# A routing pipeline that is one iteration shorter, and fewer unread products behind it

## The edit

The heads of a sequence are read out of the bank in the iteration that ends them, and their norm, the residual and the statistics of the second norm follow within one iteration of VectorE; the second root is taken one iteration sooner, between the two scatters of another sequence. Turning, logits, choice and ranks come one iteration earlier; the scatters stay in theirs. The loop has 23 iterations in place of 24. The 27 unread products of the tail's iterations are taken out, twelve at its end stay, and the value products of the second attention (`attn_values(0)`) move from the end of the tail to its first iteration.

```diff
-        LAST = NB + 8
+        LAST = NB + 7
...
             for i in range(LAST):
+
                 if 2 <= i < NB + 2:
                     head_rms(i - 2)
-                if 3 <= i < NB + 3:
-                    norm2(i - 3)
                 if 7 <= i < NB + 7:
-                    scatter(i - 7)
+                    scatter(i - 7, 0)
+                if 2 <= i < NB + 2:
+                    norm2(i - 2)
+                if 7 <= i < NB + 7:
+                    scatter(i - 7, 1)
...
             for i in range(LAST):
-                if 2 <= i < NB + 2:
-                    heads_from_psum(i - 2)
                 if i < NB:
                     decays(2 * i)
                 if i + 1 < NB:
                     query_blocks(2 * i + 2)
                 if i < NB:
                     decays(2 * i + 1)
-                if 4 <= i < NB + 4:
-                    copy_xn2T(i - 4)
+                if 1 <= i < NB + 1:
+                    heads_from_psum(i - 1)
+                if 3 <= i < NB + 3:
+                    copy_xn2T(i - 3)
...
-                if NB + 1 <= i <= NB + 2:
-                    ffn_weight(i - NB - 1)
+                if i == NB + 1:
+                    ffn_weight(0)
+                    copy_vT(0)
+                if i == NB + 2:
+                    ffn_weight(1)
...
             ffn_weight(5)
-            copy_vT(0)
```

On TensorE:

```diff
-                if 5 <= i < NB + 5:
-                    logits(i - 5)
-                if i % 2 == 1 and 7 <= i < NB + 7:
-                    ranks((i - 7) // 2)
+                if 4 <= i < NB + 4:
+                    logits(i - 4)
+                if i % 2 == 0 and 6 <= i < NB + 6:
+                    ranks((i - 6) // 2)
...
-                if NB < i < NB + 4:
-                    keep_warm(4, 3)
-                if 4 <= i < NB + 4:
-                    turn_xn2(i - 4)
-                if NB < i < NB + 6:
-                    keep_warm(3, 3)
+                if i == NB:
+                    attn_values(0)
+                if 3 <= i < NB + 3:
+                    turn_xn2(i - 3)
...
             weight(5)
-            attn_values(0)
             pe.wait_ge(xn2T_copied, NB)
             keep_warm(12)
```

More of the change, by code:

```diff
@@ L470, in norm2, with scatter @@
                                    ALU.pow).then_inc(rstd2_ready, 1)
-            def scatter(b):
+            def scatter(b, k):
                 pool.wait_ge(dest_ready, b // 2 + 1)
[L475 to L480, removed]
+                pool.indirect_dma_start(
+                    out=slots_dram[:, :],
+                    out_offset=bass.IndirectOffsetOnAxis(ap=dest[:, b, k:k + 1], axis=0),
+                    in_=xn2[:, b % 8, :], in_offset=None,
+                    bounds_check=SLOTS - 1, oob_is_err=False).then_inc(scattered[b % 8], 16)
             for i in range(LAST):
@@ L1147, in _ @@
             for i in range(LAST):
[L1149 to L1153, removed]
+                now = 2 <= i < NB + 2
+                route = i % 2 == 1 and 5 <= i < NB + 5
+                place = i % 2 == 0 and 6 <= i < NB + 6
+                jr, jp = (i - 5) // 2, (i - 6) // 2
                 if 0 < 2 * i - 1 < 2 * NB:
                     weigh(2 * i - 1)
-                if 4 <= i < NB + 4:
[L1157 to L1160, removed]
+                if now:
                     sum_squares(i - 2)
-                if route:
-                    largest(jr)
-                if one:
                     den_1(i - 2)
[L1166 to L1170, removed]
                     den_2(i - 2)
@@ L1173, in _ @@
                     query_blocks(2 * i + 3, (0, 1))
-                if one:
+                if now:
                     den_3(i - 2)
-                if two:
-                    add_heads(i - 3)
+                if route:
+                    add_router_bias(jr)
+                if now:
+                    mean_square(i - 2)
+                if 3 <= i < NB + 3:
+                    norm2(i - 3)
+                if route:
+                    largest(jr)
+                if place:
+                    rank_1(jp)
+                if i < NB:
+                    weigh(2 * i)
+                if route:
+                    largest_at(jr)
+                if place:
+                    rank_2(jp)
+                if i + 1 < NB:
+                    query_blocks(2 * i + 3, (2,))
                 if route:
                     chosen_no(jr)
[L1180 to L1183, removed]
+                if place:
+                    slot_1(jp)
+                if i + 1 < NB:
+                    query_blocks(2 * i + 3, (3,))
                 if route:
                     chosen_mask(jr)
-                if two:
-                    stats2(i - 3)
                 if place:
-                    rank_1(jp)
-                if i + 1 < NB:
-                    query_blocks(2 * i + 3, (2, 3))
+                    slot_2(jp)
+                if now:
+                    scale_heads(i - 2)
                 if route:
                     both_masks(jr)
[L1194 to L1197, removed]
+                if now:
+                    add_heads(i - 2)
                 if route:
                     seen_1(jr)
[L1200 to L1203, removed]
+                if now:
+                    stats2(i - 2)
                 if route:
                     seen_2(jr)
-                if place:
-                    slot_2(jp)
+                if now:
+                    aggr2(i - 2)
+                    var2(i - 2)
                 if 2 <= i < 2 + NL // 2:
```

## The computation

```python
h = C / (normalizer + EPS) @ v                       # each head
h = h * rsqrt(mean(square(h), -1) + 1e-06)           # head norm
x = x + h                                            # residual
xf = layernorm(x)                                    # second norm
logits = xf @ gate_w + gate_b
topk_p, topk_i = top_k(softmax(logits), 2)
rank = cumsum(mask, axis=0)                          # place of a token in its expert
slot = where(mask & (rank <= C), rank - 1, C)        # C = 320
xin = x_pad[idx]                                     # the rows of each expert
h = relu(einsum('ecd,edh->ech', xin, w1) + b1)
```

## The kernel as it stood

| | us |
|---|---|
| time, median of 3 runs (lowest to highest) | 461.16 (460.91 to 463.29) |
| the profiled execution, its time | 461.6 |
| the profiled execution, its span in the trace | 459.2 |
| PE (TensorE products) busy | 417.8, 91% of the span |
| DVE (VectorE) busy | 354.4, 77% |
| ACT (ScalarE) busy | 278.8, 61% |
| POOL (GpSimd) busy | 182.1, 40% |
| mean granted TensorE clock | 0.957 of full speed |

### Its profile

How to read it: one execution, slowest core, us unless ns; L and a number is a source line. 1 busy time by engine, 2 the same in 40 slices (tenths; PEclk the granted TensorE clock), 3 DMA queues, 4 the chain that set the end, 5 groups by cost and what they waited for, 6 DMA issues and landing times.

```text
span 459.2 us, 8268 instructions
## 1 busy us (share of the span) xinstructions
PE 417.8 (91%) x2505; PEld 336.6 (73%) x2505; DVE 354.4 (77%) x1168; ACT 278.8 (61%) x687; POOL 182.1 (40%) x189
## 2 busy tenths in 40 slices
PE   5969999999999999999999999888888789899994
PEld 1536667777645699999999998366776678879773
DVE  6764899999867386766757774269998799889885
ACT  1558788888313556756756663336776387778670
POOL 5210336777886000000000000588876367466520
PEclk9988999999856999999999999979999999999999
DMA  8996050111000425546365430221100000000014
GB/s 267 330 355 219 8 183 25 48 47 40 28 31 18 150 93 176 186 136 216 131 198 163 142 102 29 86 78 46 36 16 1 1 1 1 0 0 0 2 44 138
DMA packets 34135, 43.32 MB, mean 94 GB/s; under 512 B 4802, under 2 KB 28990, under 8 KB 34096
## 3 DMA queue, kind: packets, MB, share of 16 engines
q1 hardware_dynamic: 28768, 34.94, 23.8%
q0 software_dynamic: 3728, 7.86, 5.1%
q10 hardware_dynamic: 1600, 0.05, 0.2%
HBM read 34.46 MB, written 11.53 MB: 100 GB/s over the span
## 4 chain that ended last, share of the span: by engine, by line
PE 40%; DVE 17%; POOL 13%; issue 12%; SPq 8%; ACT 7%; DMA 2%; DVEq 0%; POOLq 0%; ACTq 0%
POOL gath L499 6%; PE bank L1515 5%; PE bank L1743 5%; PE bank L1744 4%; PE bank L1745 4%; DVE w_lo L1142 3%; SPq L346 3%; PE bank L1762 2%; PE bank L1763 2%; PE bank L1761 2%; POOL small L464 2%; POOL rstd L516 2%; PE bank L1612 2%; SPq L342 2%; PE bank L1903 2%
## 5 line engine op out<-in xcount | busy, mean ns | idle before, releaser
L499 POOL DMA_INDIRECT gath<-experts_dram,dest x32 | 34.0, 1063 | 149.1 <-DMA experts_dram<-y_sb 141.2
L1612 PEld LDWEIGHTS bank<-v_aug,scratch 128*128 128x128 f32 x256 | 32.8, 191 | 17.1 <-DVE scratch L948 8.9
L464 POOL TENSOR_TENSOR small<-small,mhalf 128x8 f32<-128x8 f32 x16 | 26.7, 1666 | 43.9 <-DVE small L1037 43.8
L1743 PE MATMUL bank<-xT_hi,w_hi 128*128 128x320 f32 x128 | 41.0, 320 | 2.1 <-issue 1.1
L726 ACT ACTIVATE h_ring<-bank,b_cur 128x320 f32<-128x320 f32 x64 | 32.9, 528 | 13.1 <-PE bank L1745 11.8
L510 POOL TENSOR_TENSOR hg_lo<-xnT,hg_hi 128x512 fp32r<-128x512 f32 x24 | 31.1, 1301 | 23.5 <-ACT hg_hi L765 23.5
L1761 PE MATMUL bank<-h_hi,w_hi 128*128 128x320 f32 x128 | 40.3, 315 | 0.0
L1763 PE MATMUL bank<-h_lo,w_hi 128*128 128x320 f32 x128 | 39.5, 309 | 0.0
L1745 PE MATMUL bank<-xT_hi,w_lo 128*128 128x320 f32 x128 | 39.5, 309 | 0.0
L1744 PE MATMUL bank<-xT_lo,w_hi 128*128 128x320 f32 x128 | 39.5, 309 | 0.0
L1762 PE MATMUL bank<-h_hi,w_lo 128*128 128x320 f32 x128 | 39.5, 309 | 0.0
(11 more groups left out here) (215 smaller groups left out, 1272.4 us busy)
## 6 DMA issues: line engine op xcount, KB each, us to landing
w_raw<-in_L_ffn_w SPq DMA_DIRECT2D x16, 1024.0 KB, 5.6
slots_dram<-zero_row POOLq DMA_DIRECT2D x1, 2560.0 KB, 14.6
ctxT<-in_ctx_T SPq DMA_DIRECT2D x4, 512.0 KB, 8.9
ctx_tok<-in_ctx SPq DMA_DIRECT2D x4, 512.0 KB, 10.8
xin<-slots_dram SPq DMA_DIRECT2D x8, 256.0 KB, 5.1
experts_dram<-y_sb SPq DMA_DIRECT2D x8, 256.0 KB, 4.7
xres<-in_x SPq DMA_DIRECT2D x3, 512.0 KB, 6.4
wraw<-in_qweights_T SPq DMA_DIRECT2D x6, 256.0 KB
```

The lines of the kernel that those rows point to most:

```text
L464: pool.tensor_tensor(small[:, 4 + b % 2, :], small[:, 2 + b % 2, :], mhalf[:, 0:NH], ALU.pow).then_inc(rms_ready, 1)
L499: pool.indirect_dma_start(out=gath[:, b % 4, k, :], out_offset=None, in_=experts_dram[:, :], in_offset=bass.IndirectOffsetOnAxis(ap=dest[: ...
L1612: ins = mm(bank[4 + b % 2][:, hh * HA:(hh + 1) * HA], cmat[:, u % 2, h, :], v_aug[:, b % 2, hh, :], start=True, stop=True)
L1743: mm(dst, w1_hi[:, c, fs], xT_hi[:, c, :], start=(c == 0), stop=False)
```

## Forecast, written ahead of the run

It took TensorE and VectorE as full in the loop, and GpSimd's and TensorE's paths as bounding the tail. A 3.0 us tail gain less 0.7 us for the clock gave net 2.3 us: 458.8 us, range 455.3 to 462.0.

## Measured

Run time went up by 2.4%.

The changed kernel takes 473.84 us (median of four runs, 471.41 to 475.58) against 462.23 us for the kernel before: ratio 1.0245, 95% interval 1.0181 to 1.0310. The forecast was 458.8 us. The profiled execution took 474.81 us (span 473.1 us, mean clock 0.939). In the table, a weighing is VectorE's product of an accumulation bank with the weights of half a sequence, two of them in an iteration; the last one ends the attention.

The account below looks back on a forecast made before the run.

Parts of the forecast that it names:

- The loop's period stays at about 5.5 us: Attention loop: TensorE and VectorE are both full, the change adds and removes no work, so the period stays about 5.5 us.
- a chain of dependent VectorE steps: Rival, attention loop: head norm behind a root adds 0.3 us in 16 iterations; with slow first expert 464 us; no own chance.
- The tail's 3.0 us: Tail after the attention loop: GpSimd's path of roots and scatters, keeping its 18 scatters, shortens by 3.0 us.
- a wait for slots on GpSimd: Tail, late scatters: ranks come one iteration sooner, so the 1.77 us wait falls to the usual 0.30, winning 1.5 us.
- a root that moves ahead: Tail, GpSimd: one root of about 0.5 us moves ahead of the stretch of roots and scatters.
- a wait ahead of a head root: GpSimd, at the start of the tail's stretch: the earlier mean square can fill the 1.03 us wait.
- Both paths end together and both have to shorten: Tail: GpSimd's path to the experts' rows (turned at 154.04 us) and TensorE's (154.2 us) must both shorten.
- The step that the value products, moved forward, leave TensorE's path for nothing: Tail, TensorE: 27 unread products (up to 12.7 us) go and the value products move forward, so that path falls away.
- The clock: Start of the experts: TensorE idles before the rows land; first expert may begin at half clock, losing 0.5 to 2 us, likeliest 0.7.

Follow-up runs that it names:

- run 1168: Not a run label: "run" is a verb here; the kernel before and the changed kernel each execute 1168 VectorE instructions.

## Looking back

### Why the prediction was wrong

The main cause is VectorE's order in the attention loop. That engine paces the loop, and the change places steps that need one another back to back on it: the same instructions, of about the same durations, but each starts 0.03 to 0.04 us behind the end of the step ahead, where an independent one starts about 0.08 us before it. With this order alone, put into the kernel before with its longer pipeline and its own tail, the kernel took 471.21 us against 463.00, ratio 1.0181; the whole change costs 1.0245. The last weighing of the attention, which ends the loop, came 7.4 us later in that run, and 8.6 us later in the changed kernel. Of the 7.4 us, 1.5 are longer query blocks (VectorE's scaling of the queries of one head) that the change does not have, so by this run the order stands for about 5.9 of the 8.6 us.

- **"The loop's period stays at about 5.5 us": this is the step that failed.** The forecast read PE (TensorE) at 6.00 and DVE (VectorE) at 5.88 of 6.00 us as full, and concluded that a change that adds no work leaves the period alone. But a full engine is the one on which order counts. In the ten iterations in which the routing to the experts ran before the change too, the steady period went from 5.44 to 5.93 us, 5.0 us in all. In the three just before them the period went from 5.2 to 6.5 us on average, 3.8 us in all. In two of these there is no choice of experts yet whose steps could stand between the dependent ones, and VectorE waits 0.45 us for the head root, GpSimd's root for the head norm; in the third the choice of experts now begins. TensorE, which had idled for 1.00 us up to 56.34 us, has a stretch at half clock there (0.50 from 58 to 60 us). Together that is the 8.6 us (0.1 us had been won ahead of these iterations). The forecast had named a chain of dependent VectorE steps as its rival, at 0.3 us more in each of 16 iterations and 464 us in all: the mechanism was right and the size too low.
- **The tail's 3.0 us: the change gained 1.2, and where the 3.0 came out, it was in part luck.** The forecast added up a wait for slots on GpSimd (1.5 us), a root that moves ahead (0.5) and a wait ahead of a head root (1.0). From the last weighing to the first turn of the experts' rows it was 35.7 us before and 34.5 us after. With the value products of the second attention put back to the end, and the unread products of constants still out, it was 32.5 us, a gain of 3.2 us. There the wait for slots had gone from 1.77 to 0.30 us as forecast, and one root fewer was left behind the last weighing. But one scatter fewer was left as well (15 for 16), three waits of 0.50 to 0.51 us ahead of roots of the second norm stood there that the forecast did not have (before: one of 0.27), and the wait of 1.03 us ahead of a head root, which the forecast counted as won, lay before the last weighing, outside of this stretch.
- **"Both paths end together and both have to shorten" failed too.** With the unread products back as well, and the value products at the end, the same stretch took 30.9 us, a gain of 4.8 us, and TensorE was done 3.3 us before the rows could be turned. The clock was 1.00 from 136 to 156 us there, and 0.50 from 132 to 156 us with the unread products out. So TensorE's path did not have to shorten, and taking the 27 products out won nothing: the kernel took 469.55 us with them and 469.05 without.
- **The step that the value products, moved forward, leave TensorE's path for nothing failed.** They took 5.38 us in front of the turn of a normed row, and VectorE waited 1.98 us for the logits behind it, GpSimd 1.89 us for the mean square behind that. With the value products at the end the kernel took 469.05 us, ratio 1.0134 in place of 1.0245. In the kernel before, with its longer pipeline, the same new tail cost nothing: 463.68 us, ratio 1.0022. There the clock was still 1.00 and the products took 3.68 us, and GpSimd waited at most 0.41 us behind them.
- **The clock: right in kind, too small.** The forecast took off 0.7 us as the likeliest loss, and 2 at most, for a first expert at half clock. From the first turn of the rows to the last activation of the experts it was 123.9 us before, 127.2 us after and 123.9 us with the value products late, where the clock was 1.00 when the experts began: a loss of 3.3 us.
- The rest of the profiled difference, 3.2 us behind the experts, is not shown to come from the change: from the last activation of the experts to the last output the same code took 177.1 to 180.5 us over the profiled executions of these kernels. In that of the changed kernel the clock was 0.83 from 370 to 390 us, where it was 1.00 before. In the medians the loss is 11.6 us, not 13.2.

The Trainium skill, "VectorE: DVE Perf Modes", section "Rules for kernel authors", says of chained VectorE operations to minimise their count and not the semaphores. The traces here differ: both kernels run 1168 VectorE instructions, and the period of the loop went from 5.44 to 5.93 us with another order of them.

What stays open is how the 3.8 us lost in the three iterations before the full routing divide between the order, the wait for the root, the earlier routing and the clock: VectorE's order with the long pipeline lost 1.9 us there, and no run took the rest apart. The wait for the root in the changed kernel (start, length, engine, line, operation, idle before):

```profile
59.50 0.43 DVE L1046 TENSOR_TENSOR work<-work,small 128x256 f32<-128x256 f32 x1 [0.45 <-POOL small L464]
```

And its stretch at half clock (busy time of PE, PEld, DVE, ACT and POOL, clock, DMA):

```profile
58.00:60.00 2.00, 2.00 (x6) 1.26 (x5) 1.47 (x5) 1.18 (x5) 1.46 (x1) 0.50 0.00 0
```

### What to carry to other kernels

On an engine that paces a loop, count the time from start to start, not the durations: moving a step behind one that it needs costs a gap at every place, and a shorter pipeline leaves fewer independent steps to fill such gaps. Before a block of products moves ahead in TensorE's order, look at what small transposes stand behind it, and who waits for those. Products that nothing needs soon, placed right before a wait for data, can have the clock up for what follows, if they last until the data are there. Where the value products at the end ran slowly (6.66 us), they and the twelve products behind them lasted, and the experts began at a clock of 0.96 and 1.00. Where they took 3.70 us, TensorE was done 3.3 us too early, and the clock was 0.50 in the first experts.

### What was not expected of the hardware

VectorE overlaps neighbouring instructions: in the trace a step that needs nothing of the one ahead starts about 0.08 us before that one's recorded end. This is lost behind a dependence, and also around instructions that start at another group of 32 partitions. The four query blocks of an iteration lie on 32 partitions each. The first, on the lowest group, still starts 0.08 us before the end of the step ahead; the other three start 0.01 to 0.03 us behind it, and so does the step that follows them. These rows of the changed kernel (start, length, engine, line, operation) show both:

```profile
101.04 0.16 DVE L1090 FIND_INDEX8 top_i<-top_v,lg 128x8 uint32<-128x8 f32 x1
101.23 0.22 DVE L940 TENSOR_SCALAR scratch<-xnT 32x128 f32<-32x128 f32 x1
101.46 0.17 DVE L1094 CAST topi<-top_i 128x4 f32<-128x4 uint32 x1
...
107.25 0.17 DVE L1133 TENSOR_SCALAR over<-rank 128x4 f32<-128x4 f32 x1
107.33 0.16 DVE L1134 SCALAR_TENSOR_TENSOR base<-topi,rank 128x4 f32<-128x4 f32 x1
```

The block at 101.23 starts after 101.04 + 0.16 us, and the cast behind it after the block's end, while the step at 107.33, which covers all partitions, starts 0.09 us before the one ahead is done. The Trainium skill, "VectorE: DVE Perf Modes", section "Two Vector instructions with no wait between them", says, as a model, that an instruction whose operands start in another group of 32 partitions than those before it starts only when every earlier one has finished. The trace agrees with these gaps. By that, splitting a pair of query blocks puts in one more such place per iteration.
